# Score products over 125 and 128 rows with zero rows, value products of 32 columns, constant key rows set in the first expert stage

### Which function is being tuned?

```
xn = layernorm(x)                                  # x: 4 x 1024 x 128
q, k, v = heads(xn @ Wqkv + bqkv)                  # 16 heads of width 8
scores = where(|i - j| <= 64, q @ k.T * 8 ** -0.5, most negative float)
attn = softmax(scores) @ v
x = x + attn @ Wout + bout + experts(xn)           # 8 experts, top 2 by a router, F = 352
```

### What was edited?

The queries' and keys' tiles have 128 partitions. Before, products of the first pass ran over 73 of them and those of the second pass over 76; now they run over 125 and 128. The three rows of the maximum move from rows 73 to 75 to rows 125 to 127, and all rows between are zero in both operands, so that the scores are the same. The value product's stationary operand becomes 32 adjacent columns in place of 9: the 9 of its head and the next 23 that lie behind them, whose results land in partitions that nobody reads; the values' tile gets 32 zero columns at its end. GpSimd now clears the rows and pads of both tiles in the first M stage, and there the constant rows are also copied in, ahead of the loads of queries and keys; before, this was done at the start of the kernel. The tiles `rows` and `ones_row` and `mask_q` have moved into memory that is used otherwise at other times.

```diff
 R_VALID = 9 * DH
-R_MAX = R_VALID + 1
-K_QK = R_VALID + 1
-K_ALL = R_MAX + 3
+R_MAX = P - 3
+K_QK = R_MAX
+K_ALL = P
...
-        vaug = sb("vaug", [P, TILES + 1, HEADS, DH + 1])
+        vflat = sb("vaug", [P, (TILES + 1) * HEADS * (DH + 1) + 32])
+        vaug = vflat[:, 0:(TILES + 1) * HEADS * (DH + 1)].rearrange("p (t h c) -> p t h c", h=HEADS, c=DH + 1)
...
+        def head_block(t, h):
+
+            k = (t * HEADS + h) * (DH + 1)
+            return vflat[:, k:k + 32]
...
             def edge_rows():
 
                 sp.wait_ge(S["rowset"], 3)
-                sp.wait_ge(S["pad"], 2)
+                sp.wait_ge(S["pad"], 8)
...
             assert n == N_W
-            edge_rows()
...
                 if isinstance(b0, int) and b0 == 0:
-                    sp.wait_ge(S["rowdma"], 16 * 5 * 2)
                     sp.wait_ge(S["w_in"], 16 * N_W)
...
             def M(b0, b1):
                 if b0 is not None:
+                    if b1 is None:
+                        edge_rows()
                     for s in range(2):
                         for a in range(2):
                             stack(a, s)
...
+            def key_rows():
+
+                for t in ks + qs:
+                    pool.memset(t[BAND:P, :, :], 0.0).then_inc(S["pad"], 1)
+                for t in ks:
+                    pool.memset(t[0:BAND, :, 0:BAND], 0.0).then_inc(S["pad"], 1)
+                    pool.memset(t[0:BAND, :, BAND + N:NPAD], 0.0).then_inc(S["pad"], 1)
+                pool.memset(rows, 0.0).then_inc(S["rowset"], 1)
+                pool.memset(ones_row, 1.0).then_inc(S["rowset"], 1)
...
             def M(b0, b1):
                 if b1 is None:
+                    key_rows()
                     return
...
                             for h in range(HPS):
-                                t = pe.matmul(o[32 * h:32 * h + DH + 1, (i % 4) * P:(i % 4 + 1) * P], vaug[:, i + j, s * HPS + h, :],
+                                t = pe.matmul(o[32 * h:32 * h + 32, (i % 4) * P:(i % 4 + 1) * P], head_block(i + j, s * HPS + h),
                                               pt[i % 2][:, h, j, :], start=False, stop=(j == 1), skip_group_check=True)
```

More of the change, by code:

```diff
@@ L69, in program @@
         minus_bc = sb("minus_bc", [96, 2, 96], BF16)
-        mask_q = sb("mask_q", [P, 2 * P], BF16)
         mask_h = sb("mask_h", [P, 3 * BAND], BF16)
@@ L161, in program @@
             winT = sb("winT", [P, 2, P], F32, sec)
-            rows = sb("rows", [1, NPAD], BF16, sec)
-            ones_row = sb("ones_row", [1, NPAD], BF16, sec)
+            mask_q = sb("mask_q", [P, 2 * P], BF16, sec)
         st1 = [t[:, k, 0:6 * P].rearrange("p (c d) -> p c d", d=P) for t in (sres, u, delta, du) for k in range(2)]
@@ L171, in program @@
         tw = tqx
+        rows, ones_row = [sres[0:1, k, 0:NPAD // 2].bitcast(BF16) for k in range(2)]
         ps = ctx.enter_context(nc.psum_tensor("ps", [P, 8, 512], F32))
@@ L336, in edge_rows @@
                 sp.wait_ge(S["rowset"], 3)
-                sp.wait_ge(S["pad"], 2)
+                sp.wait_ge(S["pad"], 8)
                 for s in range(2):
                     k3 = ks[s]
-                    sp.dma_start(qs[s][R_VALID:R_VALID + 1, :, :], ones_row[0:1, 0:N].unsqueeze(1).broadcast_to([1, HPS, N])).then_inc(S["rowdma"], 16)
-                    sp.dma_start(k3[R_VALID:R_VALID + 1, :, :], rows[0:1, :].unsqueeze(1).broadcast_to([1, HPS, NPAD])).then_inc(S["rowdma"], 16)
+                    sp.dma_start(qs[s][R_VALID:R_VALID + 1, :, :], ones_row[:, 0:N].unsqueeze(1).broadcast_to([1, HPS, N])).then_inc(S["rowdma"], 16)
+                    sp.dma_start(k3[R_VALID:R_VALID + 1, :, :], rows[:, :].unsqueeze(1).broadcast_to([1, HPS, NPAD])).then_inc(S["rowdma"], 16)
                     for j in range(3):
-                        sp.dma_start(k3[R_MAX + j:R_MAX + j + 1, :, :], ones_row[0:1, :].unsqueeze(1).broadcast_to([1, HPS, NPAD])).then_inc(S["rowdma"], 16)
+                        sp.dma_start(k3[R_MAX + j:R_MAX + j + 1, :, :], ones_row[:, :].unsqueeze(1).broadcast_to([1, HPS, NPAD])).then_inc(S["rowdma"], 16)
             ctx.enter_context(nc.allow_non_contiguous_dma(reason="biases and per-channel constants, a few KB"))
@@ L438, in M @@
                     settle(sp)
+                    if b1 is None:
+                        sp.wait_ge(S["rowdma"], 16 * 5 * 2)
             def T(b0, b1, ahead):
@@ L543, in _ @@
             c(pool.memset(vaug[:, :, :, DH:DH + 1], 1.0))
+            c(pool.memset(vflat[:, (TILES + 1) * HEADS * (DH + 1):], 0.0))
             assert n == N_CST
[L546 to L553, removed]
             for name, k in CREDIT.items():
@@ L594, in C @@
                         make(b0, b1, 0, g)
+            def key_rows():
[6 more added lines that the diff above has]
+                pool.memset(ones_row, 1.0).then_inc(S["rowset"], 1)
+                pool.wait_ge(S["rowset"], 2)
+                pool.memset(rows[:, 0:BAND], NEG)
+                pool.memset(rows[:, BAND + N:NPAD], NEG).then_inc(S["rowset"], 1)
+                pool.wait_ge(S["pad"], 8)
             def M(b0, b1):
                 if b1 is None:
+                    key_rows()
                     return
@@ L2014 @@
 N_W = 13
-N_CST = 29
+N_CST = 30
 RING = 4
```

### Where does the old version spend its time?

How to read it: one execution, slowest core, us unless ns; L and a number is a source line. 1 busy time by engine, 2 the same in 40 slices (tenths; PEclk the granted TensorE clock), 3 DMA queues, 4 the chain that set the end, 5 groups by cost and what they waited for, 6 DMA issues and landing times.

```text
span 1512.9 us, 26749 instructions
## 1 busy us (share of the span) xinstructions
PE 1316.3 (87%) x9049; PEld 789.6 (52%) x9054; DVE 1128.3 (75%) x1975; ACT 756.4 (50%) x1164; POOL 676.2 (45%) x559
## 2 busy tenths in 40 slices
PE   6899998997899988996999888997899988886777
PEld 4566554753555555752555456743555555633334
DVE  5344435367999788766899687867899787758998
ACT  4422141548676352648677252647677353544333
POOL 3000000005989343405989234405989344406784
PEclk9999876999999999999999899999999999997889
DMA  7400002015111012015111113015211012002221
GB/s 195 97 0 1 14 19 51 3 41 120 50 43 35 29 36 62 17 42 120 50 43 35 31 21 77 7 53 110 60 43 36 15 32 66 16 29 63 55 57 36
DMA packets 54513, 72.28 MB, mean 48 GB/s; under 512 B 8052, under 2 KB 25356, under 8 KB 54324
## 3 DMA queue, kind: packets, MB, share of 16 engines
q1 hardware_dynamic: 52720, 69.63, 18.0%
q10 hardware_dynamic: 1652, 0.88, 0.2%
HBM read 61.36 MB, written 9.04 MB: 47 GB/s over the span
## 4 chain that ended last, share of the span: by engine, by line
PE 66%; DVE 14%; issue 10%; ACT 5%; POOL 3%; DMA 2%; SPq 0%; DVEq 0%; POOLq 0%; ACTq 0%
PE ps L1104 16%; PE ps L1256 10%; PE ps L1118 4%; PE ps L1398 4%; PE ps L1293 4%; PE ps L1414 4%; PE ps L1298 3%; PE ps L1400 3%; DVE x_in L1717 2%; PE ps L1447 2%; DVE hc L1728 2%; PE ps L1126 2%; DVE x L1752 2%; DVE negmax L1791 2%; PE ps L1469 2%
## 5 line engine op out<-in xcount | busy, mean ns | idle before, releaser
L1104 PE MATMUL ps<-xnT,w1T 128*128 128x512 f32 (+1 forms) x768 | 375.6, 611 | 23.4 <-ACT sa L767 13.1
L578 POOL TENSOR_TENSOR dBu<-du,bs 128x512 f32<-128x512 f32 x220 | 283.1, 1295 | 47.9 <-DVE x_in L1717 24.5
L1256 PEld LDWEIGHTS ps<-w2T,hT 128*128 128x128 f32 (+1 forms) x1536 | 194.1, 196 | 88.9 <-issue 61.8
L1256 PE MATMUL ps<-w2T,hT 128*128 128x128 f32 (+1 forms) x1536 | 199.6, 282 | 20.5 <-DVE x L1752 19.5
L1104 PEld LDWEIGHTS ps<-xnT,w1T 128*128 128x128 f32 (+1 forms) x768 | 130.2, 185 | 149.8 <-issue 103.8
L873 ACT ACTIVATE ps<-delta,A_s 128x512 f32<-128x512 f32 x220 | 150.2, 689 | 110.8 <-DVE x_in L1717 83.3
L1741 DVE TENSOR_TENSOR hT<-sa,ps 128x512 f32<-128x512 f32 (+1 forms) x192 | 130.5, 680 | 100.1 <-PE ps L1104 79.1
L767 ACT ACTIVATE sa<-ps 128x512 f32<-128x512 f32 (+1 forms) x192 | 110.3, 594 | 159.0 <-PE ps L1104 158.3
L919 ACT ACTIVATE pt<-ps 128x1024 f32<-128x1024 f32 x128 | 129.9, 1021 | 97.4 <-PE ps L1400 97.4
L1791 DVE TENSOR_REDUCE negmax<-ps 128x4 f32<-128x768 f32 x128 | 120.9, 957 | 47.7 <-PE ps L1298 47.2
L586 POOL COPY x<-x 128x1024 f32<-128x1024 f32 x4 | 4.1, 1037 | 318.4 <-DVEq L195 298.3
(11 more groups left out here) (299 smaller groups left out, 2329.9 us busy)
## 6 DMA issues: line engine op xcount, KB each, us to landing
bs<-b_d SPq DMA_DIRECT2D x110, 256.0 KB, 3.3
qs<-parts_d SPq DMA_DIRECT2D x144, 64.0 KB
ks<-parts_d SPq DMA_DIRECT2D x144, 64.0 KB
parts_d<-part SPq DMA_DIRECT2D x8, 768.0 KB, 3.6
hb<-b_d SPq DMA_DIRECT2D x12, 256.0 KB, 3.8
x_in<-in_L_attn_x SPq DMA_DIRECT2D x4, 512.0 KB, 4.6
att<-b_d SPq DMA_DIRECT2D x6, 256.0 KB, 4.2
out<-x SPq DMA_DIRECT2D x3, 512.0 KB, 3.2
```

What stands on the lines that cost most here:

```text
L578: pool.tensor_tensor(dBu[g][n_ % 2][:, :] if t < last(b0) else late_product(n_, g), du[:, g, tb * HALF:(tb + 1) * HALF], bs[n_ % RING][:, ...
L1104: pe.matmul(bank((2, 6)[k % 2] if gate else k % 2)[0:m, :], w1T[:, k // 3, gate * F + f0:gate * F + f0 + m], xnT[:, BAND + tb * HALF:BAND ...
L1256: t = pe.matmul(out_bank(tb, e)[:, s * P:(s + 1) * P], hT[e % 2][0:m, c, s * P:(s + 1) * P], w2T[0:m, e, c, :], start=(c == 0), stop=(c == 2))
```

### What were the times without the change?

| | before |
|---|---|
| median of 3 runs (lowest to highest), us | 1506.89 (1505.01 to 1522.39) |
| profiled execution: its own time, its span, us | 1514.69, 1512.9 |
| TensorE matmul, busy share | 87% |
| VectorE, ScalarE, GpSimd, busy share | 75%, 50%, 45% |
| mean granted TensorE clock | 0.941 |
| chain that ended last: TensorE, VectorE, issue | 66%, 14%, 10% |

### What did the forecast say?

The prediction took TensorE at 1.2 GHz to bound the first T stage's first passes, with VectorE's 0.957 us per tile as floor. From 1507 us it took 18 us, added 4 and took 1: 1492 us, range 1480 to 1511.

### Faster or slower?

The edit saved 0.64% of the run time.

| | before | changed |
|---|---|---|
| median of 20 runs each (lowest to highest), us | 1514.84 (1503.71 to 1529.84) | 1502.84 (1496.59 to 1511.41) |
| ratio to before, 95% interval | | 0.9936 (0.9915 to 0.9957) |
| profiled execution: its own time, its span, us | 1514.69, 1512.9 | 1510.35, 1508.6 |
| mean granted TensorE clock of it | 0.941 | 0.957 |
| first T stage, us | 126.4 | 106.9 |

The change makes the kernel faster by 0.64%. The ratio leaves out executions more than 1.5% above the shortest of their kernel, here the two longest of the kernel before; the medians, which keep them, differ by 12.0 us. The T stage is measured on TensorE's timeline, from the end of the last expert product to the end of the last output product; the rest is the span less that.

The account below looks back on a forecast made before the run.

Parts of the forecast that it names:

- That the clock, and no product's own length, would decide: All products: columns streamed stay the same, so only TensorE's clock can move the time; it holds with about two in three.
- 18 us from 32 tiles of the first pass: First T stage: if the clock stays up, 32 first-pass tiles give back about 0.56 us each, 18 us.
- 4 us from the second passes: First T stage: the first tiles of the second passes give back some 4 us more, an estimate.
- That the later T stages have little to give: Later T stages: the second block's products run beside the scores, little half clock to lose, VectorE near its limit.
- 4 us against it for the wider value loads: Value products in all T stages: loading 32 columns in place of 9 costs 1 us per stage, 4 us in all.
- The 41 us: Other side: clock does not follow rows, wider value loads on the path, 20 ns for each of 4 x 512; 1548 us.
- 1 us less at the start: Kernel start: moving the clearing and constant rows to a stage where GpSimd is idle saves at most 1 us.
- 1507 - 18 + 4 - 1: Whole kernel: time before, less first-pass gain, plus wider value loads, less the start's saving; about 1492 us.

### Why was the prediction right in its mechanism and wrong in its size?

The main cause of the measured outcome: in the first T stage, where TensorE has nothing beside the attention, the zero rows of the first pass keep the granted clock up. With 125 rows in that stage's first pass and 73 in all others, the kernel took 0.9899 of the time before (0.9844 to 0.9954); with 73 rows in that stage alone it took 0.9994 (0.9957 to 1.0031); the means of the two, 1503.2 and 1512.3 us, lie 9.1 us apart. In eight traces the stage took 105.3 to 108.2 us where its first pass had 125 rows, and 114.9 to 126.4 us where it had 73. The stage has two first passes: over 73 rows seven of the eight in these traces fell to half clock and stayed there to their end; over 125 rows none did.

- That the clock, and no product's own length, would decide: right. In the traced pair the stage fell from 126.4 to 106.9 us, while the products stream as many columns as before.
- 18 us from 32 tiles of the first pass: right for TensorE's products, too much for the stage. In the traced pair TensorE's busy time for them fell from 25.7 + 25.3 = 51.0 to 17.4 + 16.6 = 34.0 us, that is by 17.0 us. But the two first passes themselves, from the first to the last score product, fell from 23.5 + 24.8 to 16.6 + 19.2 us, by 12.5 us, since part of what TensorE saves it now spends waiting for VectorE and for loads (idle 7.0 us ahead of the score products, 3.4 us before), and in the second of them the clock still falls for a moment. Averaged over the four traces of each kind it is 10.8 us.
- 4 us from the second passes, named and then left out of the sum: right. From first to last score product both together went from 28.7 + 30.4 to 26.9 + 26.9 us, 5.3 us less, and 4.0 us on average over the four traces of each kind.
- That the later T stages have little to give: right. 125 rows there alone gave no gain clear of the noise, and the three stages together were 2.0 us shorter with them, on average over four traces of each kind.
- 4 us against it for the wider value loads: too much by the traces. A load grew from 90 to 109 ns, and the six second passes of the later T stages took 180.7 us together with 9 columns and 181.7 us with 32; for all eight that is some 1.5 us, an estimate. The times can't settle it: with 9 columns put back alone the kernel took 0.9861 of the time before (0.9779 to 0.9943), against 0.9895 (0.9809 to 0.9981) for the changed kernel, with 4 runs each. The 41 us that the prediction gave as the other side, with every wider load on the path, did not come.
- 1 us less at the start, because the constant rows were no longer set there: wrong in sign, as far as these traces go. The stretch up to the first T stage took 175.8 and 176.2 us in two traces of the kernel before, and 176.7 to 179.5 us in the six traces of kernels with the rows moved. In the two that took 179.4 and 179.5 us the granted clock from 30 to 44 us was 0.76, in both of the kernel before 1.00; why is open.

The step that failed is the size of the sum, "1507 - 18 + 4 - 1", in two of its terms. The starting value, a median of three runs (1506.89), was too low: 20 runs of the kernel before give 1514.84 us. From the traced execution's own 1514.69 us the same sum gives 1499.7 us. And the 18 us took TensorE's busy time in one execution, with a low clock in both first passes, for time of the stage: the first passes gave 12.5 us in that pair and 10.8 us on average. The forecast was 14.9 us below the median of three; the medians of 20 are 12.0 us apart, and the ratio says 0.64%, some 9.7 us. Of the 10.8 us between 1492 and 1502.84, 8.0 lie in the starting value and 2.9 in the gain. That the gain came out as near as it did is in part luck: what was too much in the 18 us was made up by the second passes' 4 us, which the sum left out, and by the 4 us for the value loads, of which little came.

Behind both terms stands one thing that the prediction did not reckon with: over 73 rows the clock falls in some executions and not in others. Where only the first pass was put back to 73 rows, one of the stage's two first passes took 16.5 us at full clock and the other 24.9 us at half clock, in the same execution. The four traced stages over 73 rows average (126.4 + 122.9 + 114.9 + 126.3) / 4 = 122.6 us, not 126.4, and the four over 125 rows 106.9 us, so that the stage gives 15.7 us on average and not the 19.5 us of the traced pair. And the 46 executions of the kernel before in the repeats, whose mean granted clock is known, spread with it:

| mean granted clock of the execution | executions | mean time, us |
|---|---|---|
| under 0.945 | 16 | 1522.2 |
| 0.945 to 0.949 | 18 | 1514.0 |
| 0.950 and more | 12 | 1504.9 |

The trace that the forecast was read from had 0.941: its first T stage was the longest of the four over 73 rows, and the mean execution of the kernel before has less to win back there. The changed kernel's 20 executions lie at 0.955 to 0.964, and their spread in time, 14.8 us, is little more than half of the 26.1 us before. That the clock explains the spread of the kernel before is a reading of these executions together with the traces; no run set the clock directly.

The first pair of traces would have misled in the other direction: their spans differ by 4.3 us only, because the rest of the changed execution was 15.2 us longer. A second trace of each gave a rest of 1383.0 us for the changed kernel and 1397.1 us for the kernel before, with GpSimd's waits for the rows of B, its loads in the expert stages, at 26.3 and 31.7 us where the first pair had 35.8 and 22.3 us. So the 15.2 us are a matter of the execution and not shown as a cost of the change.

### What carries over to other kernels?

Where TensorE is busy throughout and is still granted the lower clock, look at how many rows its products use: zero rows cost no time of their own here, and with them the clock held or came back. An engine's busy time that a change saves is not yet time of the stage: 17.0 us fewer of TensorE shortened the two passes by 12.5 us. Before a gain is read from a trace, look at whether its clock is that of the other executions: a loss that comes and goes is worth its mean, not what the one trace shows. And take the stages apart on the chip, with the change in one of them alone, since the rest of two traces can differ by as much as the gain.

### What did the runs show of the hardware?

- The clock stayed at its lower level, 1.2 GHz (granted 0.50), to the end of seven of eight first passes over 73 rows, of 23.5 to 26.1 us, in which TensorE was busy for up to 6.00 of 6.00 us in a window. With zeros in 52 more rows of the same products it was at 2.4 GHz (granted 1.00) in the first of the two passes, and in the second it fell for a moment (0.64 from 230 to 234 us) and came back. Which trait of these products does it is open: no run took a number of rows between 73 and 125, or changed the 64 columns that a score product of the first pass loads. The Trainium skill, "TensorE: Matmul & The Clock Gate", section "What's actually happening", says that the clock is set "based on how busy the PE has been recently"; the traces agree that the clock follows what TensorE does, but being busy by the profile was not enough here.
- What decides that one execution falls and another does not is open. TensorE's work just ahead does not tell them apart: in the 2 us up to the first score product it was busy for 0.65, 0.63 and 0.66 us in the three traces with 73 rows whose clock then fell, and for 0.68 us in the one whose clock held. No run varied this.
- More rows cost nothing here. The second pass's product took 223 ns over 76 rows and 219 ns over 128, its weight load 101 and 98 ns, in the profile's rows over the whole span. The Trainium skill, "TensorE: Matmul & The Clock Gate", section "LDWEIGHTS (loading the stationary operand)", says that a load's time goes by columns and not by rows; the traces agree. By the Trainium skill's rate (columns over 1.2, in ns) 23 more columns are 19 ns, an estimate; the value loads grew from 90 to 109 ns, which is 19 ns. The rate fits this difference alone: 9 columns by it are 7.5 ns, an estimate, and the load took 90 ns. In the kernel's time the wider loads did not show.
